# A fourth probability buffer, free places for the value sums, a three-block product for the norm, and a straight last unit

### Which function is being tuned?

```python
def plin(x, w, b):
    return expmap0(logmap0(x) @ w + b)
...
xn = layer_norm(logmap0(x))
xm = expmap0(xn * (1 + sc_msa) + sh_msa)
q = _to_heads(plin(xm, w_q, b_q))
...
scores = jnp.einsum('bhqd,bhkd->bhqk', qt, kt) / math.sqrt(HD)
attn = jax.nn.softmax(scores, axis=-1)
out_h = expmap0(jnp.einsum('bhqk,bhkd->bhqd', attn, vt))
attn_out = plin(_from_heads(out_h), w_o, b_o)
attn_t = g_msa * logmap0(attn_out)
x = mobius_add(residual, expmap0(attn_t))
...
ff = plin(plin(xm, w_f1, b_f1), w_f2, b_f2)
ff_t = g_mlp * logmap0(ff)
return mobius_add(residual, expmap0(ff_t))
```

### Which lines change?

There are four buffers of probabilities instead of three; the fourth lies where the second feed-forward matrix was, so its first use waits for the folding to be done. Each `|` in TensorE's table now is one set of value sums, so their distance from the scores varies. The norm's product uses the symmetry of its matrix: of its four 128 x 128 blocks the lower left one is left out and the upper right one doubled. The modulation is emptied from PSUM by ScalarE and its bias added by GpSimd (the first one's by a matmul) instead of VectorE; the orders of all engines in the head are new, the folding stands later, x comes in smaller pieces, the transposing DMAs of q and k have an order of their own, and the splitting of q and k into parts takes fewer instructions. The last unit is written out by itself: rows and the small steps of the norm are interleaved, the norm of x1 comes from the factors of the sum instead of from its rows' statistics, and ScalarE and GpSimd take part of the row work.

```diff
...
-RING = 3
+RING = 4
...
+LU = LAYER_UNITS - 1
+BUSY_BEFORE_Y, BUSY_BEFORE_U2T = 10, 24
+X_PIECES = ((0, 2), (2, 4), (4, 6), (6, 8), (8, 12), (12, 16))
...
-    HEAD: "ada.0 ada.1 ada.2 ada.3 foldT.0 foldT.1 foldT.2 foldT.3 ada.4 uT.0 za.0 zv.0 zb.0 ada.5 uT.1 foldF.0"
-        " za.1 zv.1 zb.1 uT.2 foldP.0 foldF.1 za.2 zv.2 zb.2 uT.3 foldB.0 za.3",
-    2: "zv.3", 5: "zb.3", 32: "uT.4", 34: "za.4", 36: "zv.4 |", 38: "zb.4 |", 52: "uT.5", 54: "za.5",
...
+    HEAD: "ada.0 ada.1 uT.0 ada.2 za.0 zv.0 zb.0 uT.1 foldT.0 ada.3 foldT.1 ada.4 foldT.2 foldT.3 za.1 zv.1"
+        " zb.1 foldF.0 uT.2 ada.5 za.2 zv.2 zb.2 uT.3 foldP.0",
+    1: "foldF.1", 4: "za.3", 5: "zv.3", 7: "zb.3", 9: "| |", 11: "|", 12: "|", 13: "|", 16: "| |", 19: "| |",
+    21: "foldB.0", 22: "|", 24: "|", 26: "|", 27: "|", 28: "uT.4", 29: "|", 32: "za.4", 34: "zv.4", 35: "zb.4 |",
+    37: "|", 39: "|", 41: "| |", 44: "| |", 47: "| |", 49: "uT.5 |", 52: "| za.5", 54: "zv.5", 56: "zb.5",
+    59: "| | |", 60: "|", 61: "|", 63: "|", 67: "| |", 70: "y.0 y.1", 72: "| |", 75: "uT.6 |", 77: "za.6 zv.6",
...
+    255: "| | | y.6 y.7 y.8 y.9 u2T.6 u2T.7 ffG.6 ffG.7 ffF.6 ffF.7",
...
+    "kT.0 kT.1 qT.0 qT.1 qT.2 qT.3 kT.2 kT.3 kT.4 kT.5 qT.4 qT.5 kT.6 qT.6 qT.7 kT.7 qT.8 qT.9 kT.8 kT.9"
+    " kT.10 kT.11 qT.10 qT.11 qT.12 qT.13 kT.12 kT.13 kT.14 kT.15 qT.14 end_tanh.0 qT.15 end_tanh.1"
+    " end_tanh.2 last_unit.3")
...
-def among_units(at, values):
-
-    out = words(at[HEAD])
+def among_units(at):
+
+    out, summed = words(at[HEAD]), 0
     for n in range(UNITS):
         out.append(("exp", n))
-        before, _, later = at.get(n, "").rpartition("|")
-        out += words(before)
-        if values and n % KTU == 0 and n >= SUMS_LAG * KTU:
-            out.append(("sums", n // KTU - SUMS_LAG))
-        if values and n == UNITS - 1:
-            out += [("sums", UNITS // KTU - i) for i in range(SUMS_LAG, 0, -1)]
-        out += words(later)
+        for word in at.get(n, "").split():
+            if word == "|":
+                out.append(("sums", summed))
+                summed += 1
+            else:
+                out += words(word)
     return out
 
 
...
+        probs_at = [probs[:, i] for i in range(RING - 1)] + \
+            [w2_sb[:].rearrange("p f n -> p (f n)").rearrange("p (j q) -> p j q", j=HG)]
...
                 mark(mul(y2, y2, s2))
+                if n2 is not None:
+                    mark(add(sum_n2, x2, p_))
                 link(ts(p_, p_, 1.0, ALU.add))
                 mark(add(a_, p_, y2))
                 link(mul(t_, x2, y2))
                 link(add(t_, t_, p_))
+                if n2 is not None:
+                    mark(add(sum_n2, sum_n2, y2))
+                    mark(ts(n2, t_, 1.0, ALU.mult))
                 ts(t_, t_, EPS, ALU.max).then_inc(ab_ready, 1)
...
+            def load_x(i):
+                piece = slice(*X_PIECES[i])
+                sp.dma_start(x_sb[:, piece], x[:, piece]).then_inc(ld_x[i], 16)
+
+            load_x(0)
             sp.dma_start(cond_sb, cond_t).then_inc(ld_cond, 16)
+            load_x(2)
             for i in range(3):
                 sp.dma_start(ada_sb[:, :, 512 * i:512 * (i + 1)], w_ada[:, :, 512 * i:512 * (i + 1)]
                              ).then_inc(ld_ada[i], 16)
...
-                if kind == "qkT":
-
+                if kind in ("kT", "qT"):
                     sp.wait_ge(parts_ready, n // CH + 1)
                     b, cols_ = n // TB, slice(P * (n % TB), P * (n % TB + 1))
-                    sp.dma_start_transpose(kT[:, b, :, cols_], k_rows[:, n % CH]).then_inc(kT_ready[n], 16)
-                    sp.dma_start_transpose(qT[:, b, :, cols_], q_rows[:, n % CH]).then_inc(qT_ready[n], 16)
+                    if kind == "kT":
+                        sp.dma_start_transpose(kT[:, b, :, cols_], k_rows[:, n % CH]).then_inc(kT_ready[n], 16)
+                    else:
+                        sp.dma_start_transpose(qT[:, b, :, cols_], q_rows[:, n % CH]).then_inc(qT_ready[n], 16)
...
+                elif kind == "last_unit":
+                    for t in range(2):
+                        pool.wait_ge(gx_ready, t + 1)
+                        pool.wait_ge(ax_ready, UT + t + 1)
+                        work.add(u2[:, t], u2[:, t], y_sb[:, t]).then_inc(out_added, 1)
+                elif kind == "ada" and n > 0:
+                    drained(pool, kind, n)
+                    pair = mods[:, n // 3, 2 * (n % 3):2 * (n % 3) + 2].rearrange("p m d -> p (m d)")
+                    work.add(pair, pair, bada_sb[:, 512 * (n % 3):512 * (n % 3 + 1)]).then_inc(mods_ready, 1)
...
+                elif kind == "ada":
+                    copy(mods[:, n // 3, 2 * (n % 3):2 * (n % 3) + 2].rearrange("p m d -> p (m d)"), kind, n)
...
-                    copy(fg[:, n], kind, n)
+                    bank, freed = full(act, kind, n)
+                    if n == 0:
+                        act.activation(fg[:, 0, 0:D + P], bank[:, 0:D + P], ACT.Copy)
+                        act.activation(fg[:, 0, D + P:], bank[:, D + P:], ACT.Copy, scale=2.0).then_inc(freed, 1)
+                    else:
+                        act.activation(fg[:, 1, 0:D], bank[:, 0:D], ACT.Copy)
+                        act.activation(fg[:, 1, D + P:], bank[:, D + P:], ACT.Copy).then_inc(freed, 1)
...
                     if n % KTU == 0 and kt >= RING:
                         act.wait_ge(sums_done, kt - RING + 1)
-                    act.activation(probs[:, kt % RING, 2 * (n % 2):2 * (n % 2) + 2], sc_ps[:, SLOT[n]],
+                    if n == KTU * (RING - 1):
+                        for key, i in (("foldF", 0), ("foldF", 1), ("foldP", 0)):
+                            drained(act, key, i)
+                    act.activation(probs_at[kt % RING][:, 2 * (n % 2):2 * (n % 2) + 2], sc_ps[:, SLOT[n]],
                                    ACT.Exp, scale=1.0 / math.sqrt(HD)).then_inc(probs_ready, 1)
-                elif kind == "mid_sq" and on_act(kind, n) and n % UT == 0:
...
+                elif kind == "last_unit":
+
+                    act.wait_ge(stored, 16 * n)
+                    for t in range(UT):
+                        drained(act, "y", 2 * n + t)
                         square(y_sb[:, t], gz[:, t], s1[:, t:t + 1])
-                    act.wait_ge(gy_ready, 2 * v + 1)
-                    act.wait_ge(stored, 16 * v)
-                    for t in range(UT):
+                        act.wait_ge(gy_ready, 2 * n + t + 1)
                         square(x1[:, t], u2[:, t], s2[:, t:t + 1]).then_inc(ysq_ready, 1)
-                elif kind == "x1" and n == LAYER_UNITS - 1:
+                    act.wait_ge(norm_ready, 2 * n + 1)
+                    act.activation(tanh_out, tanh_in, ACT.Tanh).then_inc(tanh_ready, 1)
+
                     act.wait_ge(a_ready, 2 * n + 1)
                     for t in range(UT):
                         act.activation(y_sb[:, t], x_sb[:, UT * n + t], ACT.Copy, scale=a_[:, t:t + 1]
                                        ).then_inc(ax_ready, 1)
-                elif kind == "u2_sq" and on_act(kind, n) and n % UT == 0:
-                    for t in range(UT):
-                        act.wait_ge(u2_ready, n + t + 1)
+
+                    def u2_square(t):
+                        act.wait_ge(u2_ready, UT * n + t + 1)
                         square(u2[:, t], y_sb[:, t], usq2[:, t:t + 1]).then_inc(u2sq_ready, 1)
-                elif kind == "end_sq" and on_act(kind, n) and n % UT == 0:
+
+                    u2_square(0)
+                    u2_square(1)
+                    copy(tTs[n][:, 0:2].rearrange("p t k m -> p (t k m)"), "u2T", 2 * n)
+                    u2_square(2)
+                    u2_square(3)
+
                     for t in range(UT):
                         act.wait_ge(y_ready, t + 1)
-                        square(y_sb[:, t], u2[:, t], s1[:, t:t + 1]).then_inc(act_chain, 1)
-                    act.wait_ge(gy_ready, 2 * (n // UT) + 2)
+                        square(y_sb[:, t], b1_sb[:, D * t:D * (t + 1)], s1[:, t:t + 1])
+                        act.wait_ge(gy_ready, 2 * n + UT + t + 1)
+                        square(gz[:, t], u2[:, t], s2[:, t:t + 1]).then_inc(ysq_ready, 1)
+                    act.wait_ge(norm_ready, 2 * n + 2)
+                    act.activation(tanh_out, tanh_in, ACT.Tanh).then_inc(tanh_ready, 1)
+                    act.wait_ge(a_ready, 2 * n + 2)
                     for t in range(UT):
-                        act.wait_ge(act_chain, t + 1)
-                        square(gz[:, t], u2[:, t], s2[:, t:t + 1]).then_inc(ysq_ready, 1)
+                        act.activation(y_sb[:, t], x1[:, t], ACT.Copy, scale=a_[:, t:t + 1]).then_inc(ax_ready, 1)
...
-                    part = slice(D, 2 * D) if kind == "ffG" else slice(0, D)
+                    rows = tTs[n // 2][:, 2 * (n % 2):2 * (n % 2) + 2]
                     for t in range(2):
```

(235 more changed lines are left out.)

153 lines of the change are left out of this document (66 added, 87 removed), and 49 rows, old and new, of tables (ACT_AT, DVE_ORDER, PE_AT, POOL_ORDER).

### What did one profiled run look like?

How to read it: one execution, slowest core, us unless ns; L and a number is a source line. 1 busy time by engine, 2 the same in 40 slices (tenths; PEclk the granted TensorE clock), 3 DMA queues, 4 the chain that set the end, 5 groups by cost and what they waited for, 6 DMA issues and landing times.

```text
span 412.8 us, 6404 instructions
## 1 busy us (share of the span) xinstructions
PE 349.4 (85%) x2099; PEld 129.7 (31%) x2099; DVE 316.7 (77%) x1116; ACT 281.8 (68%) x395; POOL 69.4 (17%) x198
## 2 busy tenths in 40 slices
PE   0989996998999999999999999999999999805830
PEld 0356673111313143124422211441311261301520
DVE  4848898895594986999886939766766849489996
ACT  1052314999797977997889899959799959340130
POOL 0021022012101012203305040322121241300000
PEclk9999998999999999999999999999999999965985
DMA  7950424552014050330000600000100000010001
GB/s 284 377 192 2 81 46 78 102 65 39 2 21 83 2 101 1 28 77 2 1 2 0 154 1 2 0 2 1 52 2 0 3 1 2 0 52 0 2 1 51
DMA packets 37489, 19.69 MB, mean 48 GB/s; under 512 B 34512, under 2 KB 34768, under 8 KB 37200
## 3 DMA queue, kind: packets, MB, share of 16 engines
q1 hardware_dynamic: 36448, 16.78, 17.1%
q10 hardware_dynamic: 1008, 2.49, 1.7%
HBM read 8.79 MB, written 2.10 MB: 26 GB/s over the span
## 4 chain that ended last, share of the span: by engine, by line
PE 41%; DVE 21%; ACT 20%; issue 11%; DMA 3%; SPq 1%; POOL 1%; DVEq 0%; POOLq 0%
ACT probs L642 18%; PE sc_ps L692 13%; PE acc_ps L814 10%; PE acc_ps L692 8%; PE sc_ps L798 7%; DVE small L1231 3%; DVE small L1223 3%; DMA qT<-in_w_ada 2%; DVE qT L1231 2%; PE sc_ps L739 2%; DVE lay L1231 1%; DVE proj L1231 1%; DVE proj L1223 1%; PE acc_ps L700 1%; DVE small L1228 1%
## 5 line engine op out<-in xcount | busy, mean ns | idle before, releaser
L642 ACT ACTIVATE probs<-sc_ps 128x1024 f32<-128x1024 f32 x256 | 239.3, 1117 | 32.9 <-PE sc_ps L798 32.4
L814 PE MATMUL acc_ps<-probs,v 128*17 128x512 f32 x1024 | 134.7, 598 | 0.9 <-ACT probs L642 0.8
L798 PE MATMUL sc_ps<-qT,kT 64*128 64x512 f16 x512 | 91.4, 384 | 13.6 <-DMA qT<-parts 2.6
L798 PEld LDWEIGHTS sc_ps<-qT,kT 64*128 64x128 f16 x512 | 22.7, 93 | 140.6 <-ACT probs L642 112.3
L1223 POOL TENSOR_TENSOR small<-small 128x4 f32<-128x4 f32 (+2 forms) x113 | 44.4, 402 | 63.6 <-DVE small L1223 36.1
L1227 POOL TENSOR_SCALAR small<-small 128x4 f32<-128x4 f32 (+3 forms) x40 | 10.3, 257 | 177.2 <-DVE small L853 66.3
L1231 DVE SCALAR_TENSOR_TENSOR small<-small 128x4 f32<-128x4 f32 (+3 forms) x156 | 29.9, 195 | 5.1
L814 PEld LDWEIGHTS acc_ps<-probs,v 128*17 128x17 f32 x1024 | 16.9, 95 | 38.6 <-issue 31.2
L692 PE MATMUL acc_ps<-wqkv_sb,proj 128*128 128x512 f32 (+1 forms) x64 | 24.7, 523 | 0.8 <-ACT proj L607 0.8
L692 PE MATMUL sc_ps<-qT,small 128*128 128x512 f32 x24 | 13.9, 731 | 12.1 <-DMA qT<-in_w_ada 11.1
L707 PE MATMUL sc_ps<-qT,kT 128*128 128x512 f16 x40 | 11.8, 463 | 14.5 <-DVE lay L1231 14.5
(11 more groups left out here) (121 smaller groups left out, 436.3 us busy)
## 6 DMA issues: line engine op xcount, KB each, us to landing
out_x<-lay SPq DMA_DIRECT2D x4, 512.0 KB, 2.6
x_sb<-in_x SPq DMA_DIRECT2D x3, 512.0 KB, 20.6
qT<-in_w_ada SPq DMA_DIRECT2D x3, 512.0 KB, 11.5
attn<-in_w_f SPq DMA_DIRECT2D x1, 1024.0 KB, 17.5
w_sb<-in_w_f SPq DMA_DIRECT2D x1, 1024.0 KB, 19.4
kT<-in_b_ada ACTq DMA_DIRECT2D x1, 768.0 KB, 7.1
wqkv_sb<-in_w_qkv SPq DMA_DIRECT2D x1, 768.0 KB, 15.3
x_sb<-in_x ACTq DMA_DIRECT2D x1, 512.0 KB, 5.0
```

The costliest lines, as they stand in the source:

```text
L642: act.activation(probs[:, kt % RING, 2 * (n % 2):2 * (n % 2) + 2], sc_ps[:, SLOT[n]], ACT.Exp, scale=1.0 / math.sqrt(HD)).then_inc(probs_r ...
L798: mm = pe.matmul(sc_ps[:, SLOT[n], j], kT[rows, b, 2 * hg + n % 2, P * kt:P * (kt + 1)], qT[rows, b, 2 * hg + n % 2, QW * qh:QW * (qh + 1) ...
L814: mm = pe.matmul(acc_ps[32 * j:32 * j + HD + 1, g % 2], v1[:, TB * b + kt, HG * hg + j], probs[:, n % RING, j], start=(kt == 0), stop=(kt ...
```

### What were the times without the change?

| what | value |
|---|---|
| measured time | 413.83 us |
| the profiled execution's own time, and its span | 414.6 us, 412.8 us |
| TensorE matmul busy | 349.4 us (85%) |
| VectorE, ScalarE, GpSimd busy | 316.7, 281.8, 69.4 us |
| mean granted TensorE clock | 0.959 of full speed |
| exponentials: first and last start, median duration | 67.3 us, 353.7 us, 1.093 us |
| VectorE's additions of the modulation's bias before the first exponential | 0.69, 1.28 (two) and 1.88 us (three) |
| last score unit to the end of the span | 354.7 to 412.8 us |

### What was expected?

TensorE was taken to set the attention's pace beside projections, ScalarE in plain attention. Savings of 4 + 3 + 3 + 4.5 = 14.5 us gave 399.3 us; the prediction was 399.5 us, range 391 to 406 us.

### Did it help?

New time over old: 0.9823, so faster.

The changed kernel took 406.75 us (median of 4 runs, 406.31 to 407.82) against 413.99 us before beside it: 7.2 us less, ratio 0.9823 with a 95% interval of 0.9801 to 0.9846. Forecast were 399.5 us and a range of 391 to 406 us. The profiled execution took 406.31 us; its span is 404.1 us, 8.7 us less than the span of before. TensorE's busy time fell from 349.4 to 336.8 us, the mean granted clock from 0.959 to 0.951.

The account below looks back on a forecast made before the run.

Parts of the forecast that it names:

- the buffer and the sums' places: Plain attention: ring and free sums win half of 5 to 8 us of TensorE's idle time, 4 us.
- the three-block product: Norm's product within the attention: eight matmul records a job lose a quarter, 0.5 to 0.8 us a job, 3 us.
- the head: Before the first exponential: start 6 to 8 us earlier, counted as 3 us since work moves into the attention.
- the last unit: End of the kernel, all on the path: shorter small steps, ScalarE's copies and products and split store, together 4.5 us.
- the 2 us from interleaving rows with small steps and from the norm's factors: Last unit, 10 us of small steps between x1 centred and the dots: interleaving and norm from factors save some 2 us.
- The 2 to 3 us from ScalarE's share of the row work, the products and the split store: Last unit: ScalarE's copies and products and the split store save another 2 to 3 us.
- The line at 384.80 us: Last unit before the change: taken as the dots, ending 10 us of small steps after x1 centred at 374.71.
- the 5 us that I counted: Head into attention: part of the folding and one projection move there, about 5 us of TensorE's work.
- The bound that I took for the free places: Plain attention: TensorE's idle 1.0 to 1.6 us per 20 us stretch is the most that can be won, 5 to 8 us.

### Why was the prediction wrong in its size?

It said: 4 us from the buffer and the sums' places, 3 us from the three-block product, 3 us net from the head, 4.5 us from the last unit, 14.5 us together. Measured were 7.2 us, 8.7 in the spans of the two profiles. Of the 5.8 us that are missing in the spans, 5.7 are missing in the last unit.

**The main cause of what was measured** is that the attention starts 9.3 us earlier (first exponential at 58.0 instead of 67.3 us) and is no longer than it was (287.0 instead of 287.5 us), although more work lies in it. The largest part of the 9.3 us is the order of TensorE, and of ScalarE behind it, in the head: with the first pair of tiles put back behind four products of the modulation and the transposes of a feed-forward matrix, and ScalarE's copies in the same order, the pair's transposes start at 27.59 instead of 20.94 us, the first exponential at 64.7 us, and the kernel takes 412.17 us against 415.16 for the one before beside it: of a gain of 1.8% there are 0.7% left, which puts the order at some 4.6 of 7.3 us (an estimate from the two ratios). What remains of the head's gain, 67.3 to 64.7 us, lies in the modulation's additions that VectorE no longer makes, the cheaper split into parts and the transposing DMAs' order; these weren't tried one by one.

A part of the 9.3 us is the luck of the profiled execution. Five other kernels with the same head have their first exponential at 58.4 to 60.2 us. In the two latest of them the clock was low in the head: the four matmul records of a modulation product, which took 1.88 us at a granted clock of 1.00 in the changed kernel's profile, took 2.85 and 3.20 us, in stretches with 0.69 and 0.59. This may be most of what lies between 8.7 us in the spans and 7.2 us in the times; no profile of the changed kernel's other executions shows it.

**The step that failed is the last unit.** I counted 4.5 us saved there; it became 1.2 us longer (52.05 instead of 50.9 us from the third unit's store to the end), and with the old code for it put back the kernel took 406.47 us, the same as with the new (406.75) within the runs' spread. I added up what the new code saves and didn't ask what its steps now wait for. Of the two savings that I counted, the 2 us from interleaving rows with small steps and from the norm's factors came: 2.5 us between the first rows of x1 and of u2 (10.51 instead of 12.99 us). The 2 to 3 us from ScalarE's share of the row work, the products and the split store didn't: every other step of the last unit is longer than before, by 0.3 to 1.5 us. (The line at 384.80 us, which I took for the dots, is of u2's rows; the dots begin behind them.) What the new steps wait for:

- The fillers on TensorE (matmuls without use that keep its clock up) start at the last centred row and must be over when u2 is there. Interleaving brought the last centred row close to u2: from the fillers' start to u2's first row it is 3.5 us instead of 7.9. Their number went only from 30 to 24, 9.4 us before and 7.5 us now, so they held up the transposes, and VectorE stood idle for 2.89 us behind them. With 11 fillers instead of 24 the last unit took 49.70 us, 2.35 less, and the kernel 404.25 us.
- ScalarE's wait for the store of the third unit moved from between the two kinds of squares to ahead of the first. They start 2.6 us after the rows, when the store has landed, and the norm waits. With that wait not needed, the step took 4.56 instead of 5.95 us. In the time of the kernel this isn't clear of its variation (406.26 us), and fillers that ran 0.36 us longer gave part of it back.
- Rows and products interleaved at the end save nothing: from the first row of the result to the norm's small steps it is 4.8 us, as against 4.7 before.

The two fixes were run singly. Taken together by their traces (2.35 + 1.0) they would bring the last unit from 52.05 to 48.7 us, an estimate, 2.2 us less than before the change and half of what I forecast.

**Right in sum, wrong in its parts: head and attention.** Their terms were 10 us, and the last exponential ends 9.8 us earlier. That the sum fits is luck. The head gave 9.3 in this profile where I had said 6 to 8. The moved work is larger than the 5 us that I counted: folding products of 3.1 and 1.9 us, a bias product of 1.1 and a projection of 2.0 us stand in the attention now, 8.1 us. The three-block product saves what was said: one tile's follows the other at 0.66 us, where a whole job of two tiles took 1.83 us, so 1.83 - 1.31 = 0.52 us a job and 3.1 us for the six in the attention. So TensorE has about 5 us more to do there, and the attention is 0.5 us shorter: some 5.5 us were given back. Of these 1.6 us are the clock's. The first projection product behind the first exponential took 3.57 us before, at a granted clock of 0.56, after TensorE had been idle for 2.61 and 0.68 us; after the change it took 1.99 us at 1.00. No term of mine had that. So the 9.8 us are 1.2 from the head net of the moved work (9.3 - 8.1, against 3 forecast), 3.1 from the norm's product (3), 1.6 from the clock (nothing), and what is left, about 3.9, for places and buffer (4). That last one is a remainder and not a measurement.

**The bound that I took for the free places was read wrongly.** I took TensorE's idle time in plain attention, 1.0 to 1.6 us in 20, as the most that could be won there. With the same four buffers but the sums a fixed three key tiles behind the scores, the attention took 302.6 us and the kernel 423.51 us, 2.0% slower than before the change; with three buffers and two tiles' distance 306.0 us and 426.78 us. I had looked in the wrong place. In plain attention ScalarE sets the pace: the 145th to 160th exponential took 14.56 us with the fixed distance and 14.62 us in the changed kernel, and ScalarE was never idle in either. The difference lies among the other products, where TensorE has the most to do: the 97th to 112th exponential took 25.05 us with the fixed distance and 21.63 us in the changed kernel. Over the whole attention ScalarE was idle before exponentials for 37.1 us and 21.7 us, which is 15.4 of the 15.6 us between the two. The table lets value sums wait among the products and makes them up in plain attention (7 sets of sums in the first of these stretches and 8.5 in the second, against 8 and 8 with the fixed distance), so that scores come sooner where ScalarE lacks them. That this is what makes the difference is my reading; with the fixed distance TensorE also waits for VectorE at the sums (3.1 us), and neither was tried alone.

TensorE's room in plain attention is also larger than its idle time. Two score units take 0.61 us where both buffers are free, and 0.92 us where the second waits for ScalarE; 0.14 us of that wait are counted as idle and 0.17 us as busy. This happens 52 times in the kernel before, 51 times with the fixed distance and 6 times in the changed kernel, so some 9 us of such waits were hidden in the busy time of the kernel before (an estimate, 52 times 0.17). Sums that stand two sets in a row are cheaper as well, 1.91 us instead of two times 1.05. The Trainium skill has the ground for it in "TensorE: Matmul & The Clock Gate", section "Step-by-step: what each phase is for": the drain of one matmul overlaps the fill of the next, and an isolated one can't hide its own. The trace agrees, as one score unit alone counts 0.39 us and two in a row 0.61 us.

These two runs don't say that the places brought 15 to 20 us to the kernel before, which takes 287.5 us for its attention with three buffers and a fixed distance. The orders of the other products and of VectorE are written for the new places, and the fixed distance was put into them without a new order. They show that the table hangs together, and that one part of it can't be priced alone. Between the two, depth is worth about 3.4 us (306.0 and 302.6 us in the attention, 426.78 and 423.51 us in all), with the distance and the spare bank's list also different.

### What carries over to other kernels?

Where a unit is rewritten to be shorter, everything that was set by its old length must be set again: fillers that keep the clock up, and waits that stood behind a transfer. Look for the first instruction after each such stretch and its idle time. Where TensorE shares the pace with another engine, its idle time in the stretches that the other one sets is not the bound of what an order can win: look in the stretches that TensorE fills for work that could wait, and at how long the other engine is idle there. And look at how long the same group of matmuls takes in different places, since a wait between two of them can count in part as busy. And an earlier start of such a stage goes to the end in full only if the work pushed into it is paid for there.

### What did the runs show of the hardware?

The fillers' time depends on when they start: the first of them run at the granted clock of 0.50 that the stretch before shows (1.2 GHz), 11 took 4.59 us (0.42 us each), and 24 took 7.52 us in one run and 7.88 us in another with the same 24; 30 took 9.42 us before and 8.36 us in the run with the old last unit. The products of the last matrix, for which TensorE had stood idle for 2.1 us, took 5.38 us where the same sixteen took 3.62 us before; they were not on the path, since the rows that need them were begun at 389.07 us and found them ready.

TensorE's clock in the head was not the same from run to run of like code: four matmul records of a modulation product took 1.88 us at a granted clock of 1.00 in one profile and 3.20 us in another, in a stretch with 0.59, after idle times of 2.76 and 2.03 us ahead of the transposes before them. The first exponential came 1.5 us later in the second.

The exponentials on ScalarE have a mean recorded duration of 1042 ns in the changed kernel, 1117 ns in the one before and 1113 ns with four buffers and the fixed distance, for the same shape. That is no difference of pace: records that follow each other overlap, and all 256 together fill 240.9, 239.3 and 240.2 us, 0.94 us each. Four in a row take 3.87 us after and 3.89 us before.
